# Routing weights of a mixture of experts turned on VectorE in 32x32 blocks and stored by four DMAs

### What does this kernel compute?

```python
def _L1_ffn_ref(x, expert_sel, keys, values):
    xt = x.reshape(-1, d)
    sel = jax.nn.sigmoid(xt @ expert_sel.T)            # 32 experts
    sel_val, sel_idx = jax.lax.top_k(sel, 2)
    w = jnp.zeros((T, E)).at[jnp.arange(T)[:, None], sel_idx].add(sel_val)
    h = jax.nn.relu(jnp.einsum('td,edh->teh', xt, keys))
    out = jnp.einsum('teh,te,ehv->tv', h, w, values)
    return out.reshape(B, S, -1)
...
t = t + _L1_ffn_ref(_ln_t(t), ...)
```

### What does the change do?

VectorE turns W itself, in 32x32 blocks: WT now has 128 partitions, and partition 32 i + e holds, for expert e, tokens 32 i to 32 i + 31 of both tiles. Four DMAs, one for each i, write it to the same places in DRAM. The step moe_spread is gone from TensorE and ScalarE; the other steps keep their order. TensorE's wait for the output of the block before moves from the end of the first pair of chunks to just ahead of the first output matmul.

```diff
-        WT = sb("WT", [E, 2, N])
+        WT = sb("WT", [P, 2, TB, 32])
...
-                sp.dma_start(w_dram[b % 2].rearrange("e (k n) -> (e k) n", k=EB), WT[:, b % 2, :]).then_inc(w_out[b % 2], 16)
+                rows = w_dram[b % 2].rearrange("e (k t i n) -> i (e k) t n", k=EB, t=TB, i=4)
+                for i in range(4):
+                    sp.dma_start(rows[i], WT[32 * i:32 * i + 32, b % 2]).then_inc(w_out[b % 2], 16)
...
-                sp.wait_ge(w_out[b % 2], 16 * (b // 2 + 1))
+                sp.wait_ge(w_out[b % 2], 16 * 4 * (b // 2 + 1))
...
-                    if done("moe_spread"):
-                        pe.wait_ge(s_wT, done("moe_spread"))
...
-            def moe_spread(b):
-                pe.wait_ge(s_w, b + 1)
-                if b:
-                    pe.wait_ge(s_wT, b)
-                for t in range(TB):
-                    last = tr(hidden_ps[1][0:E, t * P:(t + 1) * P], W[:, b, t, :], ident[:, :])
-                last.then_inc(s_wT_ps, 1)
...
             def moe_out(b, q):
-
+                if q == 0 and b:
+                    pe.wait_ge(s_out_sb, b)
...
-                elif b:
-                    pe.wait_ge(s_out_sb, b)
...
-            def moe_spread(b):
-                act.wait_ge(s_wT_ps, b + 1)
-                if b >= 2:
-                    act.wait_ge(w_out[b % 2], 16 * (b // 2))
-                copy(WT[:, b % 2, :], hidden_ps[1][0:E, 0:N]).then_inc(s_wT, 1)
...
+                dve.wait_ge(s_w, b + 1)
+                if b >= 2:
+                    dve.wait_ge(w_out[b % 2], 16 * 4 * (b // 2))
+                V.transpose(WT[:, b % 2].rearrange("p t n -> p (t n)"), W[:, b].rearrange("p t e -> p (t e)")).then_inc(s_wT, 1)
```

More of the change, by code:

```diff
@@ L26 @@
     "tensor": {
[L27 to L30, removed]
+        "conv_project": (0, 1, 20, 30, 48, 95, 123, 146),
+        "conv_stack": (5, 12, 29, 45, 64, 106, 131, 158),
+        "conv_scores": (8, 15, 31, 50, 75, 110, 135, 161),
+        "conv_turn": (14, 19, 41, 58, 86, 114, 139, 170),
         "prep_sel": (16,),
-        "conv_output": (17, 22, 44, 63, 91, 118, 144, 177),
+        "conv_output": (17, 22, 44, 63, 91, 117, 142, 174),
@@ L33 @@
         "prep_keys": (18, 21),
-        "attn_transpose": (37, 53, 80, 103, 129, 152, 169, 193),
[6 rows of a table removed]
-        "attn_turn": (56, 73, 104, 123, 149, 175, 201, 217),
-        "attn_back": (59, 77, 109, 127, 153, 179, 204, 221),
-        "attn_combine": (61, 82, 112, 134, 161, 182, 207, 223),
-        "prep_w1": (65,),
-        "ffn_transpose": (74, 97, 125, 156, 184, 203, 222, 239),
-        "ffn_hidden0": (76, 105, 128, 158, 188, 206, 224, 241),
-        "ffn_hidden1": (81, 108, 135, 162, 190, 209, 226, 243),
@@ L48 @@
[L48 to L52, removed]
[3 rows of a table removed]
-        "moe_output": (136, 172, 196, 216, 240, 254, 261, 273),
-        "warm": (2, 3, 4, 6, 7, 9, 10, 11, 13, 23, 24, 25, 26, 27, 28, 32, 33, 34, 35, 36, 38, 39, 43, 46, 47, 68, 69, 70, 71, 72, 78, 79, 87, 96, 98, 99, 100, 231, 232, 233, 235, 237, 238, 248, 249, 251, 257, 263, 264, 265, 266, 267, 268, 269),
+        "attn_transpose": (37, 53, 80, 102, 128, 150, 166, 189),
[6 rows of a table added]
@@ new lines @@
+        "attn_turn": (56, 73, 103, 122, 147, 172, 197, 212),
+        "attn_back": (59, 77, 108, 126, 151, 176, 200, 216),
+        "attn_combine": (61, 82, 111, 132, 159, 179, 203, 218),
+        "prep_w1": (65,),
+        "ffn_transpose": (74, 97, 124, 154, 181, 199, 217, 233),
+        "ffn_hidden0": (76, 104, 127, 156, 184, 202, 219, 235),
+        "ffn_hidden1": (81, 107, 133, 160, 186, 205, 221, 236),
+        "ffn_output": (84, 112, 137, 165, 188, 207, 223, 238),
+        "moe_transpose": (90, 118, 143, 173, 194, 213, 228, 243),
@@ L58 @@
+        "moe_select": (92, 121, 148, 175, 196, 215, 230, 245),
[4 rows of a table added]
+        "moe_output": (134, 169, 192, 211, 234, 247, 253, 265),
+        "warm": (2, 3, 4, 6, 7, 9, 10, 11, 13, 23, 24, 25, 26, 27, 28, 32, 33, 34, 35, 36, 38, 39, 43, 46, 47, 68, 69, 70, 71, 72, 78, 79, 87, 96, 98, 99, 100, 225, 226, 227, 229, 231, 232, 241, 242, 244, 249, 255, 256, 257, 258, 259, 260, 261),
     },
     "scalar": {
-        "conv_project": (0, 1, 8, 12, 26, 58, 80, 102),
-        "conv_scores": (2, 5, 14, 24, 45, 66, 87, 110),
@@ L62 @@
-        "conv_turn": (3, 7, 17, 30, 48, 69, 89, 114),
+        "conv_project": (0, 1, 8, 12, 26, 57, 79, 100),
+        "conv_scores": (2, 5, 14, 24, 45, 65, 85, 107),
+        "conv_turn": (3, 7, 17, 30, 48, 68, 87, 111),
         "prep_sel": (4,),
         "prep_keys": (6, 11),
-        "sin_table": (9, 15, 34, 51, 71, 91, 117, 127, 145),
-        "proj_cos": (10, 18, 36, 52, 72, 92, 98, 128),
-        "proj_split": (13, 21, 40, 56, 77, 96, 108, 130),
+        "sin_table": (9, 15, 34, 51, 70, 89, 114, 123, 140),
@@ L68 @@
+        "proj_cos": (10, 18, 36, 52, 71, 90, 96, 124),
+        "proj_split": (13, 21, 40, 56, 76, 94, 105, 126),
         "prep_phi": (16,),
[5 rows of a table removed]
-        "attn_back": (29, 42, 63, 79, 100, 119, 138, 150),
-        "ffn_norm": (32, 47, 67, 85, 111, 122, 141, 153),
-        "ffn_cos": (35, 53, 74, 94, 118, 131, 146, 155),
-        "prep_w1": (38,),
-        "ffn_transpose": (39, 59, 78, 101, 123, 137, 151, 159),
-        "ffn_hidden0": (41, 61, 81, 103, 126, 139, 152, 160),
-        "ffn_hidden1": (43, 64, 83, 105, 129, 142, 154, 162),
@@ L81 @@
-        "moe_transpose": (50, 75, 95, 116, 133, 148, 157, 163),
-        "moe_select": (54, 76, 97, 120, 136, 149, 158, 164),
-        "moe_spread": (57, 84, 107, 125, 143, 156, 161, 165),
[5 rows of a table added]
+        "attn_back": (29, 42, 62, 78, 98, 116, 134, 145),
+        "ffn_norm": (32, 47, 66, 83, 108, 119, 137, 148),
+        "ffn_cos": (35, 53, 73, 92, 115, 127, 141, 150),
+        "prep_w1": (38,),
+        "ffn_transpose": (39, 58, 77, 99, 120, 133, 146, 153),
+        "ffn_hidden0": (41, 60, 80, 101, 122, 135, 147, 154),
@@ L84 @@
+        "ffn_hidden1": (43, 63, 82, 103, 125, 138, 149, 155),
+        "moe_transpose": (50, 74, 93, 113, 129, 143, 151, 156),
+        "moe_select": (54, 75, 95, 117, 132, 144, 152, 157),
     },
@@ L742, in _ @@
                 "ffn_transpose": ffn_transpose, "ffn_hidden": ffn_hidden, "ffn_output": ffn_output,
-                "moe_transpose": moe_transpose, "moe_select": moe_select, "moe_spread": moe_spread,
+                "moe_transpose": moe_transpose, "moe_select": moe_select,
                 "moe_pair": moe_pair, "moe_output": moe_output,
@@ L859, in ffn_transpose @@
                 copy(QT[:, :], b16(ffn_ps)[0:QK, 0:N]).then_inc(s_qT, 1)
-            def moe_spread(b):
-                act.wait_ge(s_wT_ps, b + 1)
-                if b >= 2:
-                    act.wait_ge(w_out[b % 2], 16 * (b // 2))
-                copy(WT[:, b % 2, :], hidden_ps[1][0:E, 0:N]).then_inc(s_wT, 1)
             run_steps("scalar", {
                 "sin_table": sin_table,
-                "moe_spread": moe_spread,
                 "ffn_transpose": ffn_transpose,
```

### What does the profiler show before the change?

The page is one execution under the profiler, slowest core; times in us unless marked ns, Lnnn a source line. Parts: engine busy times, 40 slices in busy tenths (PEclk is TensorE's granted clock), DMA queues, the critical chain, the costliest instruction groups (busy, mean ns, idle before and its releaser), DMA issues.

```text
span 194.7 us, 4211 instructions
## 1 busy us (share of the span) xinstructions
PE 180.4 (93%) x1402; PEld 127.0 (65%) x1402; DVE 128.0 (66%) x451; ACT 109.9 (56%) x224; POOL 91.9 (47%) x237
## 2 busy tenths in 40 slices
PE   7989789998989999999999999999999969999994
PEld 3556455656665768776776677858867937677672
DVE  0267878576886789688965879686385764763332
ACT  2146798986997884777288798736925223010000
POOL 4665686855386265855651563452442450110000
PEclk9999999999999999999999999999999999999999
DMA  6990000000002600053001440720190074803800
GB/s 153 335 350 6 3 2 2 3 2 3 0 0 79 146 2 0 3 141 84 2 2 37 127 91 10 169 47 3 61 215 32 4 178 103 189 0 96 185 2 27
DMA packets 7174, 14.08 MB, mean 72 GB/s; under 512 B 1120, under 2 KB 5616, under 8 KB 6128
## 3 DMA queue, kind: packets, MB, share of 16 engines
q1 hardware_dynamic: 6848, 13.65, 27.1%
q10 hardware_dynamic: 304, 0.16, 0.3%
HBM read 12.49 MB, written 1.31 MB: 71 GB/s over the span
## 4 chain that ended last, share of the span: by engine, by line
PE 48%; POOL 17%; DVE 15%; ACT 7%; issue 7%; DMA 4%; SPq 1%; POOLq 0%; DVEq 0%; ACTq 0%
PE hidden_ps L725 9%; PE moe_ps L708 8%; PE attn_ps L625 5%; PE sc_ps L611 4%; PE ffn_ps L676 4%; POOL rstd L1171 4%; DMA WB<-w_dram 3%; PE conv_ps L580 2%; PE hidden_ps L493 2%; PE attn_ps L633 1%; POOL YB L1230 1%; PE attn_ps L648 1%; POOL var L1169 1%; DVE HWT L1119 1%; ACT L788 1%
## 5 line engine op out<-in xcount | busy, mean ns | idle before, releaser
L725 PE MATMUL hidden_ps<-XTT,keys_sb 128*128 128x256 f32 x128 | 34.2, 389 | 0.7 <-DVE HWT L1119 0.7
L708 PE MATMUL moe_ps<-HWT,val_sb 128*128 128x256 f32 x128 | 33.3, 384 | 0.0
L1119 DVE SCALAR_TENSOR_TENSOR HWT<-hidden_ps,WB 128x512 f32<-128x512 f32 x32 | 21.9, 685 | 16.1 <-PE hidden_ps L725 13.7
L808 ACT ACTIVATE EB_<-sc_ps 128x1024 f32<-128x1024 f32 x28 | 28.7, 1026 | 5.6 <-PE sc_ps L611 5.4
L708 PEld LDWEIGHTS moe_ps<-HWT,val_sb 128*128 128x128 f32 x128 | 23.7, 190 | 4.7 <-DVE HWT L1119 1.0
L725 PEld LDWEIGHTS hidden_ps<-XTT,keys_sb 128*128 128x128 f32 x128 | 22.1, 190 | 5.5 <-DVE HWT L1119 3.0
L1169 POOL TENSOR_SCALAR var<-mv 128x2 f32<-128x2 f32 x24 | 5.4, 226 | 31.4 <-DVE mv L894 30.5
L611 PE MATMUL sc_ps<-HLT 32*128 32x256 f16 x224 | 17.1, 270 | 1.2 <-ACT EB_ L808 0.7
L1171 POOL TENSOR_TENSOR rstd<-var,minushalf 128x2 f32<-128x2 f32 x24 | 16.8, 700 | 2.0
L625 PE MATMUL attn_ps<-EB_,PA 128*32 128x256 f32 x256 | 16.5, 384 | 0.0
L676 PE MATMUL ffn_ps<-w2T_sb,HID 128*128 128x128 f32 x128 | 16.1, 279 | 0.0
(11 more groups left out here) (178 smaller groups left out, 367.7 us busy)
## 6 DMA issues: line engine op xcount, KB each, us to landing
WB<-w_dram SPq DMA_DIRECT2D x32, 256.0 KB, 4.5
XT<-in_xT SPq DMA_DIRECT2D x8, 128.0 KB, 5.0
out<-OB SPq DMA_DIRECT2D x8, 128.0 KB, 1.9
X<-in_x SPq DMA_DIRECT2D x7, 128.0 KB, 5.0
keys_raw<-in_keys SPq DMA_DIRECT2D x1, 512.0 KB, 5.8
val_sb<-in_values SPq DMA_DIRECT2D x1, 512.0 KB, 6.6
pb_sb<-in_pb SPq DMA_DIRECT2D x1, 464.0 KB, 5.0
w2T_sb<-in_w2T SPq DMA_DIRECT2D x1, 256.0 KB, 4.9
```

Source lines behind the costliest of these rows:

```text
L708: last = mm(moe_ps[:, 0:N], val_sb[:, k, :], HWT[:, k % 4, :], start=(k == 0), stop=(k == EB - 1), skip_group_check=True)
L725: last = mm(hidden_ps[0][:, i * N:(i + 1) * N], keys_sb[:, k * EPB:(k + 1) * EPB, :].rearrange("p e h -> p (e h)"), XTT[:, b % 4, :], star ...
L808: fn(EB_[:, 2 * p:2 * p + 2, :, :].rearrange("p h t n -> p (h t n)"), score_bank(b, p)[:, :], ACT.Exp, scale=1.0 / math.sqrt(DK)).then_inc ...
L1119: V.scalar_tensor_tensor(out=HWT[:, half, :].rearrange("p i n -> p (i n)"), in0=hidden_ps[0][:, :], scalar=0.0, in1=WB[:, b % 2, 2 * q:2 * ...
```

### How long did it take before?

| what | before |
| --- | --- |
| median of 3 runs | 196.96 us |
| span of the profiled execution | 194.7 us |
| TensorE matmul busy | 180.4 us (93%) |
| VectorE busy | 128.0 us (66%) |
| ScalarE busy | 109.9 us (56%) |
| GpSimd busy | 91.9 us (47%) |
| all DMA queues, mean rate | 72 GB/s |

### Faster or slower?

The kernel now needs 1.9% more time.

| what | after |
| --- | --- |
| median of 4 runs | 200.34 us (198.71 to 201.37); before 196.82 us (195.24 to 197.0) |
| ratio to before | 1.0193, 95% interval 1.0125 to 1.0262 |
| the same kernel timed again in a later series | 200.55 us, ratio 1.0241, interval 1.0161 to 1.0321 |
| span of the profiled execution | 198.2 us (this execution took 199.96 us) |
| TensorE / VectorE / ScalarE busy | 179.4 / 129.9 / 107.6 us |

The kernel became slower, by about 2%.

A forecast was written before the change was run, and what follows sets the result against it. Bounds: TensorE in the middle (93% busy), the last block's weights through DRAM at the end. Middle -0.85 us, end +0.2, with earlier stores saving a wait: -0.8 to -1.2 us, so 195.9 us, range 194.3 to 197.3.

The forecast's parts named there:

- three more issues: At the end: four stores instead of one put three more issues before the last, 0.30 to 0.42 us each, losing 0.9 to 1.3.
- landing would stay: At the end: the 2.34 us from the store's issue to the first read should stay, as should 6.6 us to HWT.
- the end +0.2 us: Last block: the gain of 0.9 us before the store and the loss of 0.9 to 1.3 us by issues make about +0.2.
- The 0.9 us: At the end: from the end of W to the store's issue about 0.3 us instead of 1.22, a gain of 0.9.
- saving a wait in the middle: Middle blocks: earlier stores save a wait, bringing the sum to -0.8 to -1.2 us; no separate size given.
- The gain of 0.85 us in the middle: Seven blocks before the last: -1.35 us from TensorE and +0.5 us on VectorE make about -0.85 us.
- 1.35 us from TensorE: Middle: transposes leaving TensorE free some 2.7 us over seven blocks; half is counted, -1.35 us.
- 0.5 us back on VectorE: Middle: turns of about 0.25 us add 1.75 us on VectorE over seven blocks; 0.3 of it is counted, +0.5 us.
- The rival: Whole kernel: turns on the chain, TensorE's free time spent waiting, stores landing later; about 198.0 us; chance of slower 0.19.
- The turns stand on the chain in every block: Rival's first part, every block: VectorE's turns of W lie on the chain, +1.75 us.
- half a microsecond later: Rival's part on the stores: written in pieces of 128 bytes, they land half a microsecond later.
- spent waiting: Rival's part on TensorE: the time freed there by the change is spent waiting; no separate size given.

### Why was the prediction wrong?

The forecast was 195.9 us, from 194.3 to 197.3; the kernel took 200.34 us, 1.9% more than before. The main cause is that the weights of a block go to DRAM in four stores instead of one: with those stores written as one and nothing else altered, the changed kernel took 195.58 us, ratio 1.0042 to before (0.9978 to 1.0106), level with it. With the four stores put into the kernel before and nothing else altered, it took 203.62 us. Below, the first product of a block is VectorE's first multiplication by the weights that were read back, and the last addition is the one that makes the last output block.

- **At the end, the steps were named and the price was wrong.** The prediction put three more issues of 0.30 to 0.42 us in front of the last store, said that landing would stay, and made the end +0.2 us. An issue of these stores took 0.56 to 0.60 us, so the last store left 1.87 us behind the first, and from there to the first read it took 2.80 us instead of 2.34. The 0.9 us that the shorter way from W to the store gives back came as forecast (0.91). The sum was +1.57 us. With one store for the last block alone, this stretch took 17.83 us again, against 19.41 with four and 17.84 before. The 0.46 us is not a fixed price: in other traces the last of the four stores landed 1.8 to 3.1 us after its issue.
- **The step that failed in its sign is the other stores: they were booked as "saving a wait in the middle".** They were taken to leave earlier and so to help, by the 0.15 to 0.55 us that lie between -0.85 + 0.2 and the forecast of -0.8 to -1.2, for which no row was given. The first of them did leave earlier, and nothing was saved: in block 4, the only one in the middle of the kernel before that waited for its reads (0.82 us), the first store left 2.24 us earlier, the reads 0.02 us, and the first product began at 147.14 in both traces. The reads of a block stand behind its four stores in one queue and wait for all four to land. In block 0 they left 3.13 us later than before the change, and the first product waited 0.98 us for them. In block 2 they left 1.11 us later than before and 3.03 us later than with one store, and the first product stood 1.53 us, by inference for them. With one store everywhere the last W came at 173.03, with four in all blocks but the last at 174.54, at full clock both: 1.51 us for the middle. In a second trace of the changed kernel it is less: there the weights of block 3 came 0.84 us later than with one store, in the first 1.76 us.
- **The clock was not in the sum.** In the changed kernel it fell to half (1.2 GHz) at 160 to 163 us, and from the weights of block 6 to those of block 7 it took 13.68 us, where an execution with the same stores up to there and the clock at 1.00 took 12.51: 1.17 us. In a second trace it fell in the same place, with 13.62 us from weights to weights, and at the end as well, behind the long wait for the reads. With the transposes left on TensorE, unread, it fell too and the kernel still took 198.87 us, so the missing work is not shown to be the reason. Which gap in TensorE's work decides it stays open: from 156 to 160 us, up to where it fell, TensorE was busy 2.29 us of 4, and in the execution with four stores in seven blocks, where it held, 2.28. In some executions of the kernel with one store, and of the kernel before, the mean clock was under 1.00 too.
- **The gain of 0.85 us in the middle isn't shown.** The prediction took 1.35 us from TensorE and gave 0.5 us back on VectorE. The turn cost what was said (0.245 us each, for about 0.25). With one store, the last W came 1.03 us earlier than in the one trace of before, but executions of before scatter by more than that, and by time the two kernels are level.
- **The rival had the turn as its first part.** "The turns stand on the chain in every block (+1.75 us)" is not what happened, as the kernel with one store keeps all eight turns and loses nothing that was measured. Its second part, stores "half a microsecond later", was there at the end of the first trace (0.46 us), beside the issues. Its 198.0 us also comes out only if TensorE's 1.35 us still counts as gained; with that time "spent waiting", as the rival says, its terms make 196.96 + 0.2 + 1.75 + 0.5 = 199.4 us. That this is near the 200.34 us is luck, as 1.75 us of it did not happen.

The three parts, 1.6 us at the end, 1.5 us in the middle and 1.2 us by the clock, make 4.3 us against the kernel with one store; the first traces of the two are 4.57 us apart at the last addition (195.58 and 191.01). The split is that of single traces. Between executions with the same mean clock of 0.983, four stores took 200.37 to 200.74 us and one 197.99 to 198.17, so 2.2 to 2.8 us is there without a difference in the mean clock.

The Trainium skill, page "DMA: Bandwidth & Descriptors", section "Rules for kernel authors", says to coalesce many small transfers into a large one, as under 64 KB one pays mostly overhead. This case agrees: each of the four stores moved 8 KB and took 0.56 to 0.60 us to issue at the end, and one of 32 KB took 0.54.

### What carries over to other kernels?

Price a DMA by the row of a DMA with the same shape on both sides, and where no row has it, let the range hold twice the nearest one; then count the DMAs that stand in one queue in front of those that somebody waits for. A shorter way to the first store helps only as far as the last one lands earlier too, if the reader waits for all of them. And when work is to be cut into several DMAs because of its pattern, first try to write it as one with one more dimension: here that alone was worth about 4.8 us between medians, and 2.2 to 2.8 us at the same mean clock.

### What did the runs show of the hardware that was not expected?

- The issue of a store of 32 pieces of 1 KB took 0.30 us, of 64 pieces of 128 bytes 0.56 to 0.60 us, and of 256 such pieces 0.54 us: it didn't grow with the number of pieces, but was longer for this pattern. (The times are those of the last block; over the whole kernel the four took 0.56 to 0.67 us each, the one 0.53 to 0.67.)
- An output store that came next in the queue, right behind the four stores, took 1.62 us to issue in block 2, and 0.55 us behind one store. In a second trace it took 0.58 us there, and the slowest of the four stores 1.16.
- What a store of the last block takes from its issue to landing varied between traces: with pieces of 128 bytes 2.8 and 3.1 us for the last of four in two traces of the changed kernel, 1.8 us in two other kernels with four stores, and 2.8 and 3.0 us for a single one, against 2.3 us for the single store in pieces of 1 KB before the change. The median of the changed kernel's stores was 1.8 us. The runs don't show what decides it.
